# Count matrix: ScalarE makes half of the last of a block's four wide one-hots

## The chip, the cores and the metric

The kernel runs on one core of a Trainium2 chip. The time is device microseconds of one execution; before the change it is 14090.99 us, the median of 3 runs (14089.79 to 14094.15).

## The reference

A graph of 12500 nodes (16 features each) and 400000 edges, sorted by target `dst`. A first network computes per edge a small matrix from 48 edge features, applies it to the target's features, and takes the mean over the edges of each source, twice, with batch norms. A second network is three graph convolutions over the same edges:

```
h   = h @ W
msg = norm[:, None] * h[row]            # row = src and self loops, col = dst
agg = segment_sum(msg, col, N) + b      # then relu, except in the last layer
```

Both are followed by a residual and a layer norm. The sums over edges of the three convolutions are what the stage of this change prepares: since `dst` is sorted, a block of 500 neighbouring edges reaches at most 20 consecutive targets, and for every block a matrix of counts says how often source s meets target d.

## The kernel before

Its stages run one after the other, each in a scope of its own with a barrier of all engines at its end: `prepare`, `count_blocks` (the stage touched), `place_edges`, the send and bucket stages of both passes, the means and norms, and the convolutions, which multiply the count matrices with the node features (`block_sums`).

`count_blocks` has first a short part that splits each source number into a pair (`part` 0 to 124, and a rest 0 to 99), joins the rest with the target's place in its block to a `key` between 0 and 999, and gives each edge a `weight` of 1 or 256 (even or odd target, so that one 16-bit word holds two counts). Then comes the main part:

- The 400000 edges are 800 blocks (NGB) of 4 columns (TA) of 125 edges (QA); 25 blocks (CG) are a chunk, and there are 32 chunks (NCK). `over_pairs` runs chunks 0 and 1 unrolled and the other 30 in a loop over pairs, so that most waits of this stage are on values computed from the loop's register.
- VectorE (lines 1366 to 1385) copies at each change of chunk the chunk's keys, weights and parts to fixed places. For each block it makes `hot_p` (for each of 4 x 125 edges a one-hot of its part, 504 elements wide) and then four `hot_k`, one for each column t: 1000 elements (WORDS), the edge's weight where `iota_k` equals its key and 0 elsewhere, bf16. Both tiles have two slots, used in turn; VectorE waits on `made` until TensorE has finished with the block two before.
- TensorE (lines 1387 to 1402) adds for each block hot_p[t] x hot_k[t] over the four columns t, in two halves of 500 (HALF), into two PSUM banks: eight matmuls, each t after VectorE's `hot_ready`. Four pairs of banks are used in turn.
- ScalarE (lines 1404 to 1419) moves the two banks of each block to `stage`, as 16-bit integers, when TensorE has counted up `made`.
- SyncE (lines 1421 to 1431) stores `stage` once per chunk to `counts` in DRAM (a tile for each parity of the chunk). ScalarE waits at the start of a chunk until the chunk two before is stored.
- GpSimd clears the table of a later stage with 20 DMAs.

Each engine works its own instructions in the order in which they are written; there is no planner. A one-hot on ScalarE by an absolute difference and a rectified line is already made in the send stage (lines 877, 880, 890, 894). Lines 861, 864, 905 and 897 are ScalarE's other instructions there.

Of the kernel before, what the change touches and what calls it, by code (L numbers as in the profile page):

```python
# [12 lines left out]
ALU = mybir.AluOpType  # L13
ACT = mybir.ActivationFunctionType
# [27 lines left out]
QA, TA, WA = 125, 4, 20  # L42
# [3 lines left out]
CG = 25  # L46
# [3 lines left out]
WORDS = NA * WA // 2  # L50
HALF = WORDS // 2
# [17 lines left out]
def at_least(eng, sem, value):  # L69

    if not isinstance(value, int) or value > 0:
        eng.wait_ge(sem, value)
# [1188 lines left out]
def count_blocks(nc, d, k):  # L1261

    with Scope(nc, "blocks") as c:
        key = c.sb("key", [QA, NGB * TA])
        weight = c.sb("weight", [QA, NGB * TA])
        part = c.sb("part", [QA, NGB * TA])
        iota_p = c.sb("iota_p", [QA, QE], F16)
        iota_k = c.sb("iota_k", [QA, WORDS], F16)
        with Scope(nc, "places") as x:
# [12 lines left out]
            with nc.Block() as block:  # L1282
                @block.sync
                def _(sp):
                    sp.dma_start(dst[:, :], d["dst_blocks"]).then_inc(dst_in, 16)
                    sp.dma_start(src[:, :], d["src_blocks"]).then_inc(src_in, 16)
# [47 lines left out]
        key_now = c.sb("key_now", [QA, 2, CC])  # L1334
        weight_now = c.sb("weight_now", [QA, 2, CC])
        part_now = c.sb("part_now", [QA, 2, CC, 2], F16)
        hot_p = c.sb("hot_p", [QA, 2, TA, QE], BF16)
        hot_k = c.sb("hot_k", [QA, 2, TA, WORDS], BF16)
        stage = c.sb("stage", [P, 2, CG * WORDS], I16)
        ps = c.banks(8)[0]  # L1340
        cleared, now_ready, hot_ready, made, evicted, zeroed = (c.sem(x) for x in ("cleared", "now_ready", "hot_ready", "made", "evicted", "zeroed"))
        zeros = c.sb("zeros", [P, SPAN])
        stored = [c.sem(f"stored{i}") for i in range(2)]
        PAIRS = 4
# [1 line left out]
        def over_pairs(eng, step):  # L1346
            for i in range(2):
                step(0, i)
            with eng.Fori(1, NCK // 2) as s:
                for i in range(2):  # L1350
                    step(s, i)

        with nc.Block() as block:
            @block.gpsimd
            def _(pool):
                nc.gpsimd.memset(stage[96:P, :, :], 0.0).then_inc(cleared, 1)
                pool.wait_ge(cleared, 1)
                nc.gpsimd.memset(zeros[:, :], 0.0).then_inc(cleared, 1)
                pool.wait_ge(cleared, 2)
                table = d["table"][0:NA * CAP, :].rearrange("(q r) f -> q (r f)", q=P).rearrange("q (n m s) -> n q m s", n=SPANS, s=SPAN)  # L1360
                for n in range(SPANS):
                    pool.dma_start(table[n], zeros[:, :].unsqueeze(1).to_broadcast([P, NA * CAP // P * ACC_F[0] // SPANS // SPAN, SPAN])).then_inc(zeroed, 16)
                pool.wait_ge(zeroed, 16 * SPANS)

            @block.vector
            def _(v):
                def step(s, i):
                    chunk = s * 2 + i
                    cols = bass.ds(chunk * CC, CC)
                    at_least(v, made, chunk * CG - CG)  # L1370
                    nc.vector.tensor_copy(key_now[:, i, :], key[:, cols])
                    nc.vector.tensor_copy(weight_now[:, i, :], weight[:, cols])
                    nc.vector.tensor_copy(part_now[:, i, :, :], part[:, cols].unsqueeze(2).to_broadcast([QA, CC, 2])).then_inc(now_ready, 1)
                    v.wait_ge(now_ready, chunk + 1)
                    for b in range(CG):
                        slot = (i * CG + b) % 2
                        at_least(v, made, chunk * CG + b - 1)
                        nc.vector.tensor_tensor(hot_p[:, slot, :, :].rearrange("p t (l h) -> p t l h", h=2),
                                                iota_p[:, :].rearrange("p (l h) -> p l h", h=2).unsqueeze(1).to_broadcast([QA, TA, QE // 2, 2]),
                                                part_now[:, i, b * TA:(b + 1) * TA, :].unsqueeze(2).to_broadcast([QA, TA, QE // 2, 2]), ALU.is_equal)  # L1380
                        for t in range(TA):
                            col = slice(b * TA + t, b * TA + t + 1)
                            nc.vector.tensor_scalar(hot_k[:, slot, t, :], iota_k[:, :], key_now[:, i, col], weight_now[:, i, col],  # L1383
                                                    ALU.is_equal, ALU.mult).then_inc(hot_ready, 1)
                over_pairs(v, step)

            @block.tensor
            def _(pe):
                def step(s, i):
                    for b in range(CG):  # L1390
                        j = i * CG + b
                        g = s * 2 * CG + j
                        slot, bank = j % 2, j % PAIRS * 2
                        before = PAIRS if j >= PAIRS else j + 2 * CG - max(u for u in range(2 * CG) if u % PAIRS == j)
                        at_least(pe, evicted, g - before + 1)
                        for t in range(TA):
                            pe.wait_ge(hot_ready, g * TA + t + 1)
                            for half in range(2):
                                mm = nc.tensor.matmul(ps[0:QA, bank + half, 0:HALF], hot_p[:, slot, t, 0:QA], hot_k[:, slot, t, half * HALF:(half + 1) * HALF],  # L1399
                                                      start=(t == 0), stop=(t == TA - 1))  # L1400
                        mm.then_inc(made, 1)
                over_pairs(pe, step)

            @block.scalar
            def _(act):
                act.wait_ge(cleared, 2)

                def step(s, i):
                    if not isinstance(s, int) or s > 0:
                        act.wait_ge(stored[i], 16 * s)  # L1410
                    out = stage[0:QA, i, :].rearrange("p (a g w) -> p a g w", g=CG, w=WA // 2)
                    for b in range(CG):
                        j = i * CG + b
                        g = s * 2 * CG + j
                        bank = j % PAIRS * 2
                        act.wait_ge(made, g + 1)
                        nc.scalar.activation(out[:, :, b, :].rearrange("p (h a) w -> p h a w", h=2),  # L1417
                                             ps[0:QA, bank:bank + 2, 0:HALF].rearrange("p h (a w) -> p h a w", w=WA // 2), ACT.Copy).then_inc(evicted, 1)
                over_pairs(act, step)

            @block.sync
            def _(sp):
                sp.wait_ge(cleared, 2)

                def step(s, i):
                    chunk = s * 2 + i
                    sp.wait_ge(evicted, chunk * CG + CG)
                    sp.dma_start(d["counts"][bass.ds(chunk, 1)].rearrange("o p n -> (o p) n"), stage[:, i, :]).then_inc(stored[i], 16)
                over_pairs(sp, step)
                for i in range(2):  # L1430
                    sp.wait_ge(stored[i], 16 * (NCK // 2))
# [510 lines left out]
def build(nc, a, out):  # L1942

    with ExitStack() as top:
# [54 lines left out]

        prepare(nc, d, k)  # L2000
        count_blocks(nc, d, k)
        k["sums"] = sb("sums", [NP, NA, ACC_F[0]])
        with ExitStack() as inner:
# [113 lines left out]
```

## Time and profile before

| | |
|---|---|
| median of 3 runs | 14090.99 us |
| the profiled execution's own time | 14072.42 us |
| its span in the trace | 14070.7 us |
| counting stage, first hot_p to the start of the last move | 250.51 to 1981.87 us |
| VectorE busy, whole span | 70% |
| ScalarE busy, whole span | 30% |
| TensorE busy, whole span | 78% |

The profile page is one execution. "Busy" is the time in which an engine's records lie; records of neighbours on an engine can overlap, so the sum of the durations can be more than the time that passes from start to start. PE is TensorE's matmul, PEld its weight load, DVE VectorE, ACT ScalarE, POOL GpSimd, SP SyncE. L1383 is line 1383 of the kernel.

### The profile page before, as it was taken

To read this page: it belongs to the slowest core of one execution; us is meant where nothing else is said; L and a number is where in the kernel's file an instruction comes from. 1 tells how busy PE (TensorE), PEld (TensorE's weight loads), DVE (VectorE), ACT (ScalarE), POOL (GpSimd) and SP (SyncE) were. 2 spreads that over 40 slices of the span, in tenths; PEclk is the share of its full clock that TensorE was granted. 3 is DMA by queue.
4 is the path that set the end of the run, shared out by engine and by line. 5 is a ranking of instruction groups with operands and counts; after the bars stand their busy time and mean duration, and the time that the engine had idled before them with its cause. 6 is when DMAs were issued, how large, how long until landed. Compare 5 with 4: busy or idle time off the path is not lost. (4 is left out here: it accounts for less than half of the span.)

```text
span 14070.7 us, 248347 instructions
## 1 busy us (share of the span) xinstructions
PE 10970.6 (78%) x55318; PEld 6014.3 (43%) x55318; DVE 9893.7 (70%) x19805; ACT 4238.2 (30%) x11457; POOL 6126.7 (44%) x6305
## 2 busy tenths in 40 slices
PE   2999968888888888844888888888883455999755
PEld 1333325555555555543444444444443333444533
DVE  6999989888888888888777777777778623111322
ACT  1444436555555555500222222222220000000000
POOL 1000007777777777710777777777771000000000
PEclk9999986555565555566655555555555676999677
DMA  4422222222222222222111111111113474555274
GB/s 188 199 109 127 109 106 50 49 49 49 49 49 49 49 49 49 49 94 88 47 43 44 44 43 44 44 43 44 44 43 117 182 296 168 191 195 192 95 295 203
DMA packets 1036222, 1398.00 MB, mean 99 GB/s; under 512 B 523535, under 2 KB 943731, under 8 KB 980965
## 3 DMA queue, kind: packets, MB, share of 16 engines
q1 hardware_dynamic: 825548, 1262.12, 26.2%
q0 software_dynamic: 210560, 134.55, 3.5%
q8 instruction: 50, 0.82, 0.0%
q14 instruction: 64, 0.52, 0.0%
HBM read 1029.49 MB, written 366.26 MB: 99 GB/s over the span
## 5 line engine op out<-in xcount | busy, mean ns | idle before, releaser
L778 POOL DMA_INDIRECT table<-send_msg,send_idx x6250 | 5988.4, 958 | 1953.0 <-issue 1594.1
L814 PE MATMUL send_joined<-fc_w,send_hT 49*128 49x320 f32 x12500 | 4083.0, 718 | 2.7 <-issue 0.7
L1010 DVE TENSOR_REDUCE send_msg<-send_prod 128x40 f32<-128x640 f32 (+1 forms) x2500 | 2449.9, 980 | 1091.9 <-DMA table<-send_msg,send_idx 1091.9
L1001 DVE TENSOR_TENSOR send_prod<-send_joined,send_xrow 128x640 f32<-128x640 f32 x2500 | 2471.9, 989 | 252.9 <-PE send_joined L814 183.7
L814 PEld LDWEIGHTS send_joined<-fc_w,send_hT 49*128 49x128 f32 x12500 | 2161.1, 306 | 950.5 <-issue 833.3
L793 PE MATMUL send_bank<-send_ea,fc_w 128*128 128x384 f32 x2500 | 1853.3, 841 | 169.6 <-DMA send_win<-x_terms 98.8
L1496 DVE TENSOR_TENSOR aggT<-aggT,dense_bank 128x20 f32 x2400 | 422.3, 176 | 2093.7 <-DVE aggT L1496 1574.9
L1399 PE MATMUL blocks_joined<-blocks_hot_k,blocks_hot_p 125*125 125x500 bf16 x6400 | 1590.4, 391 | 227.9 <-DVE blocks_hot_k L1383 125.3
L1480 PE MATMUL dense_bank<-dense_ring,terms 125*64 125x500 fp8e4 x9600 | 1193.6, 407 | 547.6 <-DVE aggT L1496 517.1
L861 ACT ACTIVATE send_hT<-send_bank,fc_b 128x384 f32<-128x384 f32 x1250 | 721.2, 577 | 2781.4 <-PE send_bank L793 2780.9
L1383 DVE TENSOR_SCALAR blocks_hot_k<-blocks_iota_k,blocks_key_now,blocks_weight_now 125x1000 bf16<-125x1000 f16 x3200 | 1518.7, 543 | 0.0
L1417 ACT ACTIVATE blocks_stage<-blocks_joined 125x1000 int16<-125x1000 f32 x800 | 811.6, 1014 | 1096.6 <-PE blocks_joined L1399 1096.6
L1399 PEld LDWEIGHTS blocks_joined<-blocks_hot_k,blocks_hot_p 125*125 125x125 bf16 x6400 | 615.7, 135 | 1203.3 <-DVE blocks_hot_k L1383 1171.4
L1480 PEld LDWEIGHTS dense_bank<-dense_ring,terms 125*64 125x64 bf16 x9600 | 631.0, 119 | 1102.6 <-issue 761.8
L890 ACT ACTIVATE send_off_key<-iota_b,key 128x100 f32<-128x100 f32 x3125 | 898.4, 362 | 0.0
L1117 PE MATMUL bucket_bank<-bucket_planes,bucket_hot 128*128 128x96 bf16 (+1 forms) x7000 | 416.9, 236 | 584.5 <-DVE bucket_planes L1102 579.8
L798 PEld LDWEIGHTS send_bank<-send_win_q,send_hot_t 128*128 128x128 bf16 x3750 | 416.2, 135 | 935.3 <-issue 908.8
L1475 PE MATMUL dense_bank<-dense_ring,terms 125*128 125x500 fp8e4 x3200 | 704.7, 376 | 9.4 <-DMA dense_ring<-counts 9.4
L653 POOL MEMSET starts<- 1x100 f32 x1 | 0.2, 171 | 1597.0 <-POOLq L131 1597.0
L877 ACT ACTIVATE send_off_node<-send_dst_q,base_p 128x256 f32<-128x256 int32 x1250 | 626.8, 501 | 217.7 <-DMA send_win<-x_terms 101.1
L793 PEld LDWEIGHTS send_bank<-send_ea,fc_w 128*128 128x128 f32 x2500 | 589.4, 291 | 236.1 <-issue 170.1
L1848 ACT ACTIVATE gcn_hidT<-gcn_bank 64x500 f32<-64x500 f32 x25 | 14.5, 580 | 2150.5 <-PE gcn_bank L1801 2150.5
(266 smaller groups left out, 9382.0 us busy)
## 6 DMA issues: line engine op xcount, KB each, us to landing
dense_ring<-counts SPq DMA_DIRECT2D x384, 1562.5 KB
counts<-blocks_stage SPq DMA_DIRECT2D x32, 6250.0 KB
bucket_planes<-table SPq DMA_DIRECT2D x200, 560.0 KB
table<-send_msg,send_idx POOLq DMA_INDIRECT x6250
send_ea<-in_ea_t SPq DMA_DIRECT2D x1250, 72.0 KB
send_dst_q<-in_dst_rows SPq DMA_DIRECT2D x1250, 64.0 KB
send_ea<-in_ea_t SPq DMA_DIRECT2D x1250, 48.0 KB
table<-blocks_zeros POOLq DMA_DIRECT2D x20, 2800.0 KB
```

Of the source, the lines that this page charges most:

```text
L778: pool.indirect_dma_start(rows, bass.IndirectOffsetOnAxis(ap=idx[:, slot, t:t + 1], axis=0), msg[:, slot, t, at:msgw], None).then_inc(land ...
L793: nc.tensor.matmul(h_ps[:, 0:UP * P], w1[:, :], ea[:, slot, :], start=True, stop=True).then_inc(h_made, 1)
L814: nc.tensor.matmul(w_ps[:, t, 0:nin * nout], hT[own, slot, t // 2 * P:(t // 2 + 1) * P], w2[own, :], start=True, stop=True).then_inc(w_mad ...
L861: nc.scalar.activation(hT[:, slot, :], h_ps[:, 0:UP * P], ACT.Relu, bias=b1[:, 0:1]).then_inc(h_ready, 1)
L890: ins = nc.scalar.activation(off_key[:, t, :], k["iota_b"][:, :], ACT.Abs, bias=k["key"][:, bass.ds(g * T + t, 1)])
L1001: nc.vector.tensor_tensor(prod[:, lot, :, :], w_ps[:, lot, 0:nin * nout].rearrange("p t (o i) -> p t o i", i=nin), xrow[:, slot, lot, 0:ni ...
L1010: nc.vector.tensor_reduce(msg[:, slot, LOTS[n], 0:nout], prod[:, LOTS[n], :, :], AX.X, ALU.add).then_inc(sums, 1)
L1383: nc.vector.tensor_scalar(hot_k[:, slot, t, :], iota_k[:, :], key_now[:, i, col], weight_now[:, i, col], ALU.is_equal, ALU.mult).then_inc( ...
L1399: mm = nc.tensor.matmul(ps[0:QA, bank + half, 0:HALF], hot_p[:, slot, t, 0:QA], hot_k[:, slot, t, half * HALF:(half + 1) * HALF], start=(t ...
L1417: nc.scalar.activation(out[:, :, b, :].rearrange("p (h a) w -> p h a w", h=2), ps[0:QA, bank:bank + 2, 0:HALF].rearrange("p h (a w) -> p h ...
L1475: nc.tensor.matmul(bank[i][:, 0:CW], k["terms"][:, node, 0:P], counts[0:NP, a, :], start=(node == 0), stop=False, skip_group_check=True)
L1480: mm = nc.tensor.matmul(bank[i][side:side + SIDE, 0:CW], left, counts[0:NP, a, :], start=(node < 2 and layer != 1), stop=(node >= NA - 2), ...
```

## The change

ScalarE makes the upper half (500 of 1000 elements) of the hot_k of each block's last column (t = 3). With key and weight of the edge it computes |iota - key| into `off_k`, and then relu(weight - weight x |iota - key|), which is the weight where the two are equal and 0 elsewhere. VectorE makes the lower half of that hot_k and the three others whole. For ScalarE's operands VectorE copies at each change of chunk the negated keys and weights of the last columns. ScalarE makes the half of block b+1 ahead of its move of block b; at a chunk's start it makes that of block 0. TensorE waits with the last matmul of a block for `half_ready` also. The `hot_k` slot is guarded on ScalarE by `made`, `off_k` by `half_ready`.

```diff
--- before.py
+++ after.py
@@ -1338,7 +1338,11 @@
         hot_k = c.sb("hot_k", [QA, 2, TA, WORDS], BF16)
         stage = c.sb("stage", [P, 2, CG * WORDS], I16)
         ps = c.banks(8)[0]
-        cleared, now_ready, hot_ready, made, evicted, zeroed = (c.sem(x) for x in ("cleared", "now_ready", "hot_ready", "made", "evicted", "zeroed"))
+        off_k = c.sb("off_k", [QA, HALF])
+        key_away = c.sb("key_away", [QA, 2, CG])
+        weight_away = c.sb("weight_away", [QA, 2, CG])
+        cleared, now_ready, hot_ready, made, evicted, zeroed, off_ready, half_ready = (
+            c.sem(x) for x in ("cleared", "now_ready", "hot_ready", "made", "evicted", "zeroed", "off_ready", "half_ready"))
         zeros = c.sb("zeros", [P, SPAN])
         stored = [c.sem(f"stored{i}") for i in range(2)]
         PAIRS = 4
@@ -1368,6 +1372,9 @@
                     chunk = s * 2 + i
                     cols = bass.ds(chunk * CC, CC)
                     at_least(v, made, chunk * CG - CG)
+                    last = lambda t: t[:, cols].rearrange("q (b t) -> q b t", t=TA)[:, :, TA - 1]
+                    nc.vector.tensor_scalar(key_away[:, i, :], last(key), -1.0, None, ALU.mult)
+                    nc.vector.tensor_scalar(weight_away[:, i, :], last(weight), -1.0, None, ALU.mult)
                     nc.vector.tensor_copy(key_now[:, i, :], key[:, cols])
                     nc.vector.tensor_copy(weight_now[:, i, :], weight[:, cols])
                     nc.vector.tensor_copy(part_now[:, i, :, :], part[:, cols].unsqueeze(2).to_broadcast([QA, CC, 2])).then_inc(now_ready, 1)
@@ -1380,7 +1387,8 @@
                                                 part_now[:, i, b * TA:(b + 1) * TA, :].unsqueeze(2).to_broadcast([QA, TA, QE // 2, 2]), ALU.is_equal)
                         for t in range(TA):
                             col = slice(b * TA + t, b * TA + t + 1)
-                            nc.vector.tensor_scalar(hot_k[:, slot, t, :], iota_k[:, :], key_now[:, i, col], weight_now[:, i, col],
+                            mine = slice(0, HALF if t == TA - 1 else WORDS)
+                            nc.vector.tensor_scalar(hot_k[:, slot, t, mine], iota_k[:, mine], key_now[:, i, col], weight_now[:, i, col],
                                                     ALU.is_equal, ALU.mult).then_inc(hot_ready, 1)
                 over_pairs(v, step)
 
@@ -1396,6 +1404,8 @@
                         for t in range(TA):
                             pe.wait_ge(hot_ready, g * TA + t + 1)
                             for half in range(2):
+                                if t == TA - 1 and half == 1:
+                                    pe.wait_ge(half_ready, g + 1)
                                 mm = nc.tensor.matmul(ps[0:QA, bank + half, 0:HALF], hot_p[:, slot, t, 0:QA], hot_k[:, slot, t, half * HALF:(half + 1) * HALF],
                                                       start=(t == 0), stop=(t == TA - 1))
                         mm.then_inc(made, 1)
@@ -1409,13 +1419,34 @@
                     if not isinstance(s, int) or s > 0:
                         act.wait_ge(stored[i], 16 * s)
                     out = stage[0:QA, i, :].rearrange("p (a g w) -> p a g w", g=CG, w=WA // 2)
-                    for b in range(CG):
+                    chunk = s * 2 + i
+                    act.wait_ge(now_ready, chunk + 1)
+
+                    def half_hot(b):
+
+                        j = i * CG + b
+                        g = s * 2 * CG + j
+                        col = b * TA + TA - 1
+                        at_least(act, half_ready, g)
+                        nc.scalar.activation(off_k[:, :], iota_k[:, HALF:WORDS], ACT.Abs, bias=key_away[:, i, b:b + 1]).then_inc(off_ready, 1)
+                        act.wait_ge(off_ready, g + 1)
+                        at_least(act, made, g - 1)
+                        nc.scalar.activation(hot_k[:, j % 2, TA - 1, HALF:WORDS], off_k[:, :], ACT.Relu, scale=weight_away[:, i, b:b + 1],
+                                             bias=weight_now[:, i, col:col + 1]).then_inc(half_ready, 1)
+
+                    def move(b):
+
                         j = i * CG + b
                         g = s * 2 * CG + j
                         bank = j % PAIRS * 2
                         act.wait_ge(made, g + 1)
                         nc.scalar.activation(out[:, :, b, :].rearrange("p (h a) w -> p h a w", h=2),
                                              ps[0:QA, bank:bank + 2, 0:HALF].rearrange("p h (a w) -> p h a w", w=WA // 2), ACT.Copy).then_inc(evicted, 1)
+                    half_hot(0)
+                    for b in range(CG):
+                        if b + 1 < CG:
+                            half_hot(b + 1)
+                        move(b)
                 over_pairs(act, step)
 
             @block.sync
```

## Rows read from the trace of the kernel before

**Rows 1.** The page: busy time, and the span in 40 slices.
```profile
PE 10970.6 (78%) x55318; PEld 6014.3 (43%) x55318; DVE 9893.7 (70%) x19805; ACT 4238.2 (30%) x11457; POOL 6126.7 (44%) x6305
...
DVE  6999989888888888888777777777778623111322
```

**Rows 2.** Groups, 250 to 1985: busy us, mean ns | idle before.
```profile
L1383 DVE TENSOR_SCALAR blocks_hot_k<-blocks_iota_k,blocks_key_now,blocks_weight_now 125x1000 bf16<-125x1000 f16 x3200 | 1518.7, 543 | 0.0
L1417 ACT ACTIVATE blocks_stage<-blocks_joined 125x1000 int16<-125x1000 f32 x800 | 811.6, 1014 | 1096.6 <-PE blocks_joined L1399 1096.6
L1399 PEld LDWEIGHTS blocks_joined<-blocks_hot_k,blocks_hot_p 125*125 125x125 bf16 x6400 | 615.7, 135 | 1203.3 <-DVE blocks_hot_k L1383 1171.4 <-issue 31.8
```

**Rows 3.** Timeline, one block: start us, us, engine.
```profile
999.97 0.41 DVE L1378 TENSOR_TENSOR blocks_hot_p<-blocks_iota_p,blocks_part_now 125x504 bf16<-125x504 f16 x1
...
1000.30 1.88 DVE L1383 TENSOR_SCALAR blocks_hot_k<-blocks_iota_k,blocks_key_now,blocks_weight_now 125x1000 bf16<-125x1000 f16 x4
...
1002.10 0.41 DVE L1378 TENSOR_TENSOR blocks_hot_p<-blocks_iota_p,blocks_part_now 125x504 bf16<-125x504 f16 x1
...
1002.91 1.01 ACT L1417 ACTIVATE blocks_stage<-blocks_joined 125x1000 int16<-125x1000 f32 x1 [1.11 <-PE blocks_joined L1399]
```

**Rows 4.** Timeline of the stage's start.
```profile
250.51 0.42 DVE L1378 TENSOR_TENSOR blocks_hot_p<-blocks_iota_p,blocks_part_now 125x504 bf16<-125x504 f16 x1
...
253.16 0.23 PEld L1399 LDWEIGHTS blocks_joined<-blocks_hot_k,blocks_hot_p 125*125 125x125 bf16 x1 [0.19 <-issue]
...
255.13 1.01 ACT L1417 ACTIVATE blocks_stage<-blocks_joined 125x1000 int16<-125x1000 f32 x1 [180.44 <-PE blocks_joined L1399]
...
256.68 0.40 DVE L1378 TENSOR_TENSOR blocks_hot_p<-blocks_iota_p,blocks_part_now 125x504 bf16<-125x504 f16 x1
...
257.69 0.19 PEld L1399 LDWEIGHTS blocks_joined<-blocks_hot_k,blocks_hot_p 125*125 125x125 bf16 x2 [0.69 <-DVE blocks_hot_k L1383]
...
260.19 0.40 DVE L1378 TENSOR_TENSOR blocks_hot_p<-blocks_iota_p,blocks_part_now 125x504 bf16<-125x504 f16 x1
```

**Rows 5.** Timeline of the stage's end.
```profile
1981.87 1.01 ACT L1417 ACTIVATE blocks_stage<-blocks_joined 125x1000 int16<-125x1000 f32 x1 [1.11 <-PE blocks_joined L1399]
...
2000.26 0.35 SPq L645 DMA_DIRECT2D sort_src<-in_src_pos  x1
```

**Rows 6.** Timeline of a change of chunk.
```profile
525.39 0.21 DVE L1371 COPY blocks_key_now<-blocks_key 125x100 f32 x1
...
526.03 0.42 DVE L1378 TENSOR_TENSOR blocks_hot_p<-blocks_iota_p,blocks_part_now 125x504 bf16<-125x504 f16 x1
```

**Rows 7.** Groups of ACT by shape, the whole span.
```profile
L890 ACT ACTIVATE send_off_key<-iota_b,key 128x100 f32<-128x100 f32 x3125 | 898.4, 362 | 0.0
...
L861 ACT ACTIVATE send_hT<-send_bank,fc_b 128x384 f32<-128x384 f32 x1250 | 721.2, 577 | 2781.4 <-PE send_bank L793 2780.9 <-issue 0.2
...
L880 ACT ACTIVATE send_hot_t<-send_off_node 128x256 bf16<-128x256 f32 x1250 | 520.7, 417 | 39.7
L894 ACT ACTIVATE send_hot_b<-send_off_key 128x500 bf16<-128x500 f32 x625 | 387.4, 620 | 19.8
...
L864 ACT ACTIVATE send_xrow<-send_bank 128x80 f32<-128x80 f32 x625 | 142.6, 228 | 2.9 <-PE send_bank L801 1.9 <-issue 1.0
...
L270 ACT ACT_TABLE_LOAD x1 | 1.3, 1283 | 0.8 <-PEq L2110 0.8
```

**Rows 8.** Timeline of ACT in the send stage.
```profile
4004.88 0.42 ACT L880 ACTIVATE send_hot_t<-send_off_node 128x256 bf16<-128x256 f32 x1
4005.20 1.44 ACT L890 ACTIVATE send_off_key<-iota_b,key 128x100 f32<-128x100 f32 x5
```

**Rows 9.** Line 890, and waits of ACT, whole span.
```profile
L890 ACTq FUSED_REGOPS  x3075: 46/46/51, 2123.0 to 5993.8; - x193
...
ACT send_off_node L877 <- issue: 37.8, 123, 0.5
```

**Rows 10.** Stretch: us, busy PE, PEld, DVE, ACT, POOL; granted clock.
```profile
500.00:1900.00 1400.00, 1291.01 (x5195) 496.83 (x5194) 1396.80 (x3325) 658.41 (x649) 0.00 (x0) 1.00 0.28 119
```

## The prediction

> **What bounds the kernel now.** I read the page's busy shares first [rows 1]: VectorE (DVE) is at 9 tenths from the second slice to the fifth, which is the counting stage that the change touches. In that stage the granted clock of TensorE is 1.00 [rows 10], its level of 2.4 GHz. Then the groups of that stage [rows 2]: 3200 hot_k of 543 ns on DVE with no idle time before them, 6400 weight loads, one for each matmul, on TensorE (PE), which stand idle 1171.4 us for DVE's one-hots, and 800 moves of 1014 ns on ACT, which stands idle 1096.6 us for PE. No group of the stage has ACT as its releaser. DVE is the bound, and ACT is free for 1.11 us ahead of each move.
>
> The timeline gives the beat [rows 3]. A block goes from one hot_p to the next in 2.13 us (999.97 to 1002.10): 0.33 for hot_p and 0.45 for each of four hot_k. The records are 0.41 and 0.53 us long because neighbours overlap; the beat goes by starts. ACT's move starts 0.73 us after the block's last hot_k ends (1002.18 to 1002.91), and two matmuls lie in this.
>
> The stage runs from its first hot_p at 250.51 to its last move at 1981.87 [rows 4, 5], 1731.4 us. Of this 800 x 2.13 are 1704; 31 changes of chunk cost 0.64 us each (525.39 to 526.03) [rows 6], 20 us; the rest, about 8 us, is the start, where hot_p starts are 3.5 us apart while POOL issues its table transfers. Behind the last move come SP's store and a barrier, and the next stage starts at 2000.26. Nothing of the next stage runs beside this one, so what the stage gains or loses goes whole into the time.
>
> **The change, part by part.**
>
> *DVE, less work.* One of four hot_k is 500 elements wide instead of 1000. No row has a 500-wide one of this kind; its step is between 0.225 (all proportional) and 0.45 us (nothing saved). DVE's block then takes 1.90 to 2.13 us; I take 2.00, as some of a step is fixed. Two negated copies of 25 strided elements per chunk are at most like the copy of line 1371, 0.21 us [rows 6]: 0.42 a chunk, 13 us over the stage. All this counts only if DVE stays the bound.
>
> *ACT, more work.* ACT gets an Abs and a Relu of 500 elements per block, in front of each move. The same pair already runs in the send stage [rows 7, 8], so I price it there.
> - Slope: Relu of 256 elements takes 417 ns, of 500 takes 620 (scale and bias immediate): 0.832 ns an element, and 204 ns at none.
> - Abs with a bias read from a tile: 362 ns for 100 elements, so 362 + 400 x 0.832 = 695 for 500, and 279 at none. A tile operand therefore costs 75 ns. From PSUM the copy of 80 elements takes 228, which gives 481 for 384, and the Relu with a tile bias takes 577: 96 ns. I take 86.
> - The new Relu has two tile operands, scale and bias: 620 + 2 x 86 = 792 ns. No row has two. The bounds are 620 (both free) and 620 + 2 x 96 = 812.
> - The Relu waits on a semaphore for its own Abs. In the send stage that leaves 32 ns idle before the Relu (39.7 us over 1250; 19.8 over 625, there with a second wait behind the first, as here). So Abs to Relu takes 695 + 32 = 727 ns.
> - Where nothing is waited for, the next ACTIVATE starts about 95 ns before the end of the last (4004.88 to 4005.20 behind a 417 ns Relu) [rows 8]. So Relu to move takes 697, and move to Abs 1014 - 95 = 919.
>
> ACT's beat: 0.727 + 0.697 + 0.919 = 2.343 us. In plain words, 1.11 us were free and 1.42 come in. The beat is over DVE's at either of its bounds, so ACT is the new bound and DVE's saving buys nothing; DVE will sit idle 0.2 to 0.4 us a block.
>
> The row says that a tile operand costs 75 to 96 ns. The Trainium skill (ScalarE: Activation LUTs, section What ACT_TABLE_LOAD costs) puts an ACTIVATE with immediates at 186 ns + 0.833 ns an element, each pointer operand at 93 more and the overlap of neighbours at 93. By it the three steps would be an estimated 0.729, 0.696 and 0.921, 2.346 us in all, where the rows give 2.343. The same page (Rules for kernel authors) wants relu on VectorE, since that is up to three times faster per element in bf16; in the trace DVE makes 1000 elements in a step of 0.45 us and ACT needs two passes of 500 for half of that, so the trace agrees.
>
> *New waits.* There are four.
> - ACT's Abs waits for the previous Relu, which is older than a move: nothing.
> - ACT's Relu waits for the matmuls of two blocks earlier, since it writes their slot. Those matmuls ended a beat before: nothing. Moves queue behind this wait, and SP's store behind the moves.
> - PE waits for the half before its last matmul of a block. From then to the move is at most the 0.73 us of [rows 3]. The move of this block comes only behind the move of the block before (0.92), so ACT doesn't see it. PE's next seven matmuls need about 7 x 0.21 us (half of the 0.42 us, 0.19 idle and 0.23 busy, at which the stage's first weight loads follow each other [rows 4]) and are done before the next half arrives, 2.34 later.
> - DVE may fill a slot when PE is done with it: made(g-1) to the one-hots of g+1 is 2.0 us, and PE's end 0.73 more; 2.7 us against two beats of 4.7.
> At a change of chunk ACT waits for the new keys. DVE is ahead of ACT by then, so its 0.64 us (now at most 1.06) is hidden and ACT's sum stays whole. The stores (one per 25 blocks) get 58 us each instead of 54, and ACT never waited for them.
>
> *Function switches.* Relu, Abs, Copy and Sqrt all run in the trace with one table load in all [rows 7]: nothing.
>
> *Start.* The first move can't start before about 255.1, as now, since the first block's one-hots and matmuls take so long [rows 4]; ACT's first four activations end at about 253.4: 1.7 us lost. Then come about four blocks in which DVE needs some 3.1 us (3.5 less half of a slowed step of 0.8) while ACT needs 2.34: 3 us. Sum 5 us.
>
> *Sum.* First hot_p to last move: 800 x 2.343 - 0.9 + 5 = 1878.5 us, against 1731.4: +147 us. The profiled execution took 14072.4 us (span 14070.7) and so becomes 14219; the median of the three runs is 18.6 us above it, 14091.0, and becomes **14238 us**. A difference of 0.2% (28 us) is about what can be told from none.
>
> **The forecast's own range.** Low: tile operands at 75 ns, no gap before the Relu, overlap 100 ns: 0.695 + 0.670 + 0.914 = 2.279, stage +95, 14186. High: the register arithmetic of two waits (46 ns each [rows 9]) is exposed in each block: 2.43, stage +217, 14308.
>
> **Rivals.**
> 1. *DVE stays the bound; faster.* Place: ACT's three instructions. If they fit into DVE's 2.00 us, the stage gains 800 x 0.13 - 13, about 91: 14000. The deciding point is 1.08 us for the added pair; the rows give 1.42. For it: ACT is busy only 30% of the span and 47% of the stage [rows 1, 10]. Against it: every ACTIVATE row. 4%.
> 2. *Nearly even.* Both tile operands of the Relu are free: beat 2.343 - 0.172 = 2.171, stage +9: 14100. For it: no row has this form. Against it: one operand costs 75 to 96 in two places. 5%.
> 3. *ACT's sequencer becomes a cost.* Each block has four waits on values computed in a register. In the send stage the Abs behind several such waits stands idle 123 times with "issue" as the cause, 0.31 us on the mean and 0.5 at most [rows 9]. If 0.3 is exposed in every block: 2.64, stage +387: 14478. Against it: it occurs behind short instructions, while here a 1.0 us move covers the Abs, and the same pair has 32 ns. 8%.
> 4. *TensorE's clock falls.* PE will pause for the half in every block. At the lower level a matmul takes 0.42 us (the weight load at 253.16 [rows 4]; 500 columns in it are the 1.2 GHz level) and a block 3.34, stage about +965: 15056. Against it: at 257.69 two weight loads take 0.19 us together instead of 0.42 apart, which is the 2.4 GHz level, though blocks were then 3.5 us apart and PE had work for less of the time than it will have; later the granted clock was 1.00 throughout [rows 10]. 3%.
> 5. *The turn through PE is exposed*: ACT's move waits 0.73 us for the half just written, in every block: 3.07, +580: 14820. It would need the move of the same block right behind its Relu, and the order has another move between. 2%.
>
> **From cases to numbers.** The forecast has 78%. Range 14180 to 14315: it holds the forecast's range with a little on either side and leaves out rivals 1 to 5 (22%, of which 2 lies 80 us below). Faster 0.04 (rival 1), within 0.2% 0.05 (rival 2), slower 0.91 (the rest).
>
> **What would show it.** ACT near 99% busy between 250 and 2128, its Relu near 790 ns and Abs near 695; the largest wait of the stage no longer PE for DVE but PE for ACT's line of the Relu, and DVE idle on PE; move starts 2.34 us apart; everything behind the stage later by 147 us and unchanged in length. A beat under 2.2 us, ACT idle before its moves, or a granted clock under 1 would make the prediction wrong.

## The result, and the profile after

The changed kernel takes 14232.94 us (median of 4 runs, 14228.35 to 14233.17), the kernel before, run beside it, 14091.74: ratio 1.0099, 95% interval 1.0082 to 1.0117. That is 141 us slower. Forecast were 147 us and 14238.

The page after answers to [rows 1]. ScalarE (ACT) is at 9 tenths in slices two to six, the counting stage; before it had 4 there, and 3 in the last of them. The last line is that of the kernel before:

```profile
PE 10896.6 (77%) x55318; PEld 6222.0 (44%) x55318; DVE 9858.7 (69%) x19869; ACT 5264.7 (37%) x13057; POOL 6144.6 (43%) x6305
...
DVE  6999888888888888889677777777778722211222
ACT  2999994555555555520222222222220000000000
...
ACT  1444436555555555500222222222220000000000
```

The groups of the stage, 250 to 2135 us, answer to [rows 2] (busy us, mean ns | idle before, releaser). Line 1431 is the new Abs, 1434 the new Relu, 1443 the move, 1391 VectorE's (DVE) hot_k:

```profile
L1391 DVE TENSOR_SCALAR blocks_hot_k<-blocks_iota_k,blocks_key_now,blocks_weight_now 125x1000 bf16<-125x1000 f16 x2400 | 1152.5, 536 | 0.0
...
L1443 ACT ACTIVATE blocks_stage<-blocks_joined 125x1000 int16<-125x1000 f32 x800 | 791.3, 993 | 3.4 <-PE blocks_joined L1409 3.4
L1434 ACT ACTIVATE blocks_hot_k<-blocks_off_k,blocks_weight_now,blocks_weight_away 125x500 bf16<-125x500 f32 x800 | 642.8, 804 | 27.9
L1431 ACT ACTIVATE blocks_off_k<-blocks_iota_k,blocks_key_away 125x500 f32<-125x500 f16 x800 | 556.6, 696 | 176.9 <-DVE blocks_part_now L1380 175.9
L1385 DVE TENSOR_TENSOR blocks_hot_p<-blocks_iota_p,blocks_part_now 125x504 bf16<-125x504 f16 x800 | 336.4, 420 | 180.3 <-PE blocks_joined L1409 172.0
L1391 DVE TENSOR_SCALAR blocks_hot_k<-blocks_iota_k,blocks_key_now,blocks_weight_now 125x500 bf16<-125x500 f16 x800 | 325.9, 407 | 0.0
```

Before the change ACT stood idle 1096.6 us ahead of its moves; now it is 3.4. DVE had no idle time; now it waits 172.0 us for TensorE (PE), because PE waits for ACT. The waits of the same stretch (us in total, times, longest) say so in that order:

```profile
PEld blocks_joined L1409 <- ACT blocks_hot_k L1434: 672.3, 759, 1.8
PE blocks_joined L1409 <- ACT blocks_hot_k L1434: 334.3, 757, 1.3
...
DVE blocks_hot_p L1385 <- PE blocks_joined L1409: 172.0, 625, 1.1
```

One block in the timeline answers to [rows 3] (start us, us, engine). From Abs to Abs it is 2.33 us, and ACT's three steps, from start to start, are 0.73, 0.71 and 0.89; the only gap in them is the 0.03 us ahead of the Relu.

```profile
1001.07 1.46 PEld L1409 LDWEIGHTS blocks_joined<-blocks_hot_k,blocks_hot_p 125*125 125x125 bf16 x8 [0.87 <-ACT blocks_hot_k L1434]
...
1001.54 0.42 DVE L1385 TENSOR_TENSOR blocks_hot_p<-blocks_iota_p,blocks_part_now 125x504 bf16<-125x504 f16 x1 [0.24 <-PE blocks_joined L1409]
1001.82 0.70 ACT L1431 ACTIVATE blocks_off_k<-blocks_iota_k,blocks_key_away 125x500 f32<-125x500 f16 x1
...
1002.55 0.80 ACT L1434 ACTIVATE blocks_hot_k<-blocks_off_k,blocks_weight_now,blocks_weight_away 125x500 bf16<-125x500 f32 x1
1003.26 0.99 ACT L1443 ACTIVATE blocks_stage<-blocks_joined 125x1000 int16<-125x1000 f32 x1
...
1004.15 0.70 ACT L1431 ACTIVATE blocks_off_k<-blocks_iota_k,blocks_key_away 125x500 f32<-125x500 f16 x1
```

The stage's end answers to [rows 5]. The first hot_p starts at 250.80, the last of the two moves here at 2123.84: 1873.0 us, against 1731.4 before. The next stage starts 142.0 us later than before (2000.26).

```profile
2122.94 1.89 ACT L1443 ACTIVATE blocks_stage<-blocks_joined 125x1000 int16<-125x1000 f32 x2
...
2142.22 0.35 SPq L645 DMA_DIRECT2D sort_src<-in_src_pos  x1
```

The two profiled executions differ by 160 us, 18 more than this. The 18 lie behind the stage: from the next stage's first DMA to the end it is 12088.9 us here and 12070.4 before. They are no part of the change. The kernel with ScalarE's work alone (below) takes 12071.9 there, and runs of the kernel before, beside later kernels, differ by more (14069.5 to 14099.8). The medians differ by 141, and so does the stage.

### The profile page after: what moved, and what is told of

It reads as the page before. It is cut to its first block and busy times, and to the rows that moved or that the text cites. A ratio compares the mean times of both kernels' runs of the same rounds, so it can differ in the third digit from the quotient of the medians.

```text
span 14231.1 us, 251680 instructions
## 1 busy us (share of the span) xinstructions
PE 10896.6 (77%) x55318; PEld 6222.0 (44%) x55318; DVE 9858.7 (69%) x19869; ACT 5264.7 (37%) x13057; POOL 6144.6 (43%) x6305
## 5 line engine op out<-in xcount | busy, mean ns | idle before, releaser
L1409 PE MATMUL blocks_joined<-blocks_hot_k,blocks_hot_p 125*125 125x500 bf16 x6400 | 1525.8, 380 | 434.0 <-ACT blocks_hot_k L1434 334.3
L1391 DVE TENSOR_SCALAR blocks_hot_k<-blocks_iota_k,blocks_key_now,blocks_weight_now 125x1000 bf16<-125x1000 f16 (+1 forms) x3200 | 1411.1, 504 | 0.0
L1409 PEld LDWEIGHTS blocks_joined<-blocks_hot_k,blocks_hot_p 125*125 125x125 bf16 x6400 | 827.1, 136 | 1133.6 <-ACT blocks_hot_k L1434 672.3
L897 ACT ACTIVATE send_msg<-label 128x5 f32 (+1 forms) x625 | 131.8, 211 | 1544.0 <-DMA table<-send_msg,send_idx 1544.0
```

Source lines behind the costliest of these rows:

```text
L1391: nc.vector.tensor_scalar(hot_k[:, slot, t, mine], iota_k[:, mine], key_now[:, i, col], weight_now[:, i, col], ALU.is_equal, ALU.mult).the ...
```

## The experiments

The theory: each engine has a beat of its own, ACT 2.33 us and VectorE 2.00, and the longer one counts. Two kernels below (VectorE's saving alone and the Relu with immediates) make other counts. The program has a general branch for inputs that its dense counts don't fit, and these two go through it, 492,800 and 492,893 us in all; of them only the counting stage is read, from first hot_p to the start of the last move.

### VectorE's saving alone

```diff
+                nc.vector.memset(hot_k[:, :, TA - 1, HALF:WORDS], 0.0)
...
-                                if t == TA - 1 and half == 1:
-                                    pe.wait_ge(half_ready, g + 1)
...
-                    half_hot(0)
                     for b in range(CG):
-                        if b + 1 < CG:
-                            half_hot(b + 1)
                         move(b)
```

> The change's saving by itself: VectorE makes only the lower half of a block's last hot_k, ScalarE makes nothing of it (the upper half of that one-hot stays 0, so these edges are missing from the counts), TensorE doesn't wait for it. Theory (VectorE sets the beat unless ScalarE is slower; a 500-wide hot_k ends 129 ns earlier than a 1000-wide one): beat 2.13 - 0.13 = 2.00 us, stage 1731 - 104 + 6 for the two negated copies = 1633, time 14092 - 98 = 13994. Rival (a hot_k's step is fixed): beat 2.13, time 14098. Rival (the step is proportional): beat 1.91, 13918.

The stage ran from 250.46 to 1884.34: 1633.9 us, 97.5 less than before, where 1633 was expected. Its timeline (start us, us, engine) has DVE's hot_p 2.00 us apart, with ACT waiting before each move:

```profile
1001.17 0.42 DVE L1385 TENSOR_TENSOR blocks_hot_p<-blocks_iota_p,blocks_part_now 125x504 bf16<-125x504 f16 x1
...
1002.09 1.01 ACT L1442 ACTIVATE blocks_stage<-blocks_joined 125x1000 int16<-125x1000 f32 x1 [0.98 <-PE blocks_joined L1408]
...
1003.17 0.42 DVE L1385 TENSOR_TENSOR blocks_hot_p<-blocks_iota_p,blocks_part_now 125x504 bf16<-125x504 f16 x1
```

So half the width saves 0.13 of the step of 0.45 us. The change could have won about 98 us, had the half that VectorE gives up cost no other engine's time.

### ScalarE's work alone

```diff
+        spare_k = c.sb("spare_k", [QA, 2, HALF], BF16)
...
-                            mine = slice(0, HALF if t == TA - 1 else WORDS)
+                            mine = slice(0, WORDS)
...
-                        nc.scalar.activation(hot_k[:, j % 2, TA - 1, HALF:WORDS], off_k ...
+                        nc.scalar.activation(spare_k[:, j % 2, :], off_k ...
```

> The change's added ScalarE work by itself: VectorE makes all four hot_k whole again; ScalarE makes its half all the same but into a tile that nothing reads, and TensorE waits for it as in the changed kernel. Theory (ScalarE's line of three instructions is the whole bound, VectorE's saving buys nothing): beat 2.33 as in the changed kernel, VectorE at 2.13 of it, time 14233 within 10. Rival (VectorE's work still counts beside it, by the slots or by shared ports): beat 2.46, 14337.

14213.73 us against 14073.2 of the kernel before run beside it: +140.5 us, ratio 1.0099 (1.0082 to 1.0116), the same as the whole change. The stage takes 1872.8 us, against 1873.0. (The absolute time stands 19 us under the expected one since the kernel before does so too.) In its groups DVE still waits a little, 19.4 us for PE, with its full load:

```profile
L1386 DVE TENSOR_TENSOR blocks_hot_p<-blocks_iota_p,blocks_part_now 125x504 bf16<-125x504 f16 x800 | 336.6, 421 | 81.9 <-PE blocks_joined L1410 19.4
```

The change's whole loss is ACT's added work, and the work taken from DVE is worth nothing beside it.

### The Relu with immediates

```diff
-... ACT.Relu, scale=weight_away[:, i, b:b + 1],
-                                             bias=weight_now[:, i, col:col + 1]) ...
+... ACT.Relu, scale=-1.0,
+                                             bias=1.0) ...
```

> The changed kernel with scale -1 and bias 1 as immediates in ScalarE's Relu instead of two tile operands (that half's counts lose their weights). Theory (the two operands cost 804 - 620 = 184 ns and all of it is on the path): beat 2.33 - 0.184 = 2.146, stage 1873 - 147 = 1726, time 14086, that of the kernel before. Rival (the waits between ScalarE and TensorE hold the beat up as well): beat over 2.2, over 14130. Rival (operands cost nothing, the Relu is long for another reason): 14233.

The stage ran from 250.4 to 1977.4: 1727.0 us, 146 less than with tile operands, against 147 expected. The Relu takes 620 ns instead of 804, and ACT's other two steps stay as they were:

```profile
L1431 ACT ACTIVATE blocks_off_k<-blocks_iota_k,blocks_key_away 125x500 f32<-125x500 f16 x800 | 558.1, 698 | 176.7 <-DVE blocks_part_now L1380 175.7
L1434 ACT ACTIVATE blocks_hot_k<-blocks_off_k 125x500 bf16<-125x500 f32 x800 | 496.1, 620 | 26.6
```

ACT is still the longer one, 2.15 us a block against VectorE's 2.00, and DVE's waits for PE shrink from 172.0 to 14.1 us. Two operands cost 184 ns together, 92 each if they cost the same, and all of it lies on the path: 800 x 0.184 is 147. In the prediction 86 was taken from bounds of 75 and 96.

### The move right behind its own half

```diff
-                    half_hot(0)
                     for b in range(CG):
-                        if b + 1 < CG:
-                            half_hot(b + 1)
+                        half_hot(b)
                         move(b)
```

> The changed kernel with ScalarE's order half(b), move(b) instead of half(b+1), move(b). Theory (the other order hides TensorE's last matmul behind the move of the block before): each move now waits for it; 0.73 us from one-hot to move before the change less one matmul of 0.21 is 0.52, and 0.09 of overlap is lost, so beat 2.33 + 0.61 = 2.94, time 14233 + 490 = 14720. Rival (ScalarE's busy time is all that counts, the order doesn't): 14233.

14710.19 us, 637 over the kernel before and 496 over the one with ScalarE's work alone, which ran on the same chip; 490 was expected. The beat is 2.96 (1000.69 to 1003.65). The order of the change hides the 0.51 us in the brackets, in which the move waits for PE, and about 0.1 of overlap between Relu and move:

```profile
1000.69 1.01 ACT L1443 ACTIVATE blocks_stage<-blocks_joined 125x1000 int16<-125x1000 f32 x1 [0.51 <-PE blocks_joined L1409]
...
1001.60 0.70 ACT L1431 ACTIVATE blocks_off_k<-blocks_iota_k,blocks_key_away 125x500 f32<-125x500 f16 x1
1002.33 0.80 ACT L1434 ACTIVATE blocks_hot_k<-blocks_off_k,blocks_weight_now,blocks_weight_away 125x500 bf16<-125x500 f32 x1
...
1003.65 1.01 ACT L1443 ACTIVATE blocks_stage<-blocks_joined 125x1000 int16<-125x1000 f32 x1 [0.51 <-PE blocks_joined L1409]
```

### A narrower tail

```diff
+TAIL = 320
...
-                            mine = slice(0, HALF if t == TA - 1 else WORDS)
+                            mine = slice(0, WORDS - TAIL if t == TA - 1 else WORDS)
...
-                        nc.scalar.activation(off_k[:, :], iota_k[:, HALF:WORDS], ACT.Abs ...
+                        nc.scalar.activation(off_k[:, :], iota_k[:, WORDS - TAIL:WORDS], ACT.Abs ...
...
-                        nc.scalar.activation(hot_k[:, j % 2, TA - 1, HALF:WORDS], off_k ...
+                        nc.scalar.activation(hot_k[:, j % 2, TA - 1, WORDS - TAIL:WORDS], off_k ...
```

> The changed kernel with ScalarE making the last 320 instead of 500 of the 1000 elements, VectorE the first 680. Theory (each engine has its own beat and the longer one counts): ScalarE 2.33 - 2 x 180 x 0.833 ns = 2.03 us, VectorE 2.13 - 0.64 x 0.13 = 2.05; VectorE is just the longer: stage 800 x 2.05 + 31 x 0.84 + 8 = 1672, 60 us less than before the change. Rival (two engines so near each other with two slots between them delay one another): beat 2.1 or more, 15 us or less gained. Rival (a short ACTIVATE pays a fixed price that the model lacks): slower than before.

14032.72 us, ratio 0.9955 (0.9942 to 0.9969): faster than the kernel before. The stage went from 250.48 to 1921.93, 1671.5 us; 1672 was expected. From 500 to 1600 us (busy PE, PEld, DVE, ACT, POOL) DVE is full and ACT at 96%. Neither holds the other up noticeably: between 260 and 1900 us DVE has no wait at all, and ACT's waits for PE are some 34 us in the stage:

```profile
500.00:1600.00 1100.00, 1037.08 (x4231) 434.32 (x4229) 1097.42 (x2750) 1060.62 (x1588) 0.00 (x0) 1.00 0.28 122
```

With 180 elements fewer on ACT the sign of the change turns. The idea was sound and its size was not.

### Whole one-hots in some of the blocks

```diff
+OWN = (1, 3, 6, 8, 11, 13, 16, 18, 21, 23)
...
+                            if t == TA - 1 and b in OWN:
+                                continue
...
-                        nc.scalar.activation(hot_k[:, j % 2, TA - 1, HALF:WORDS], off_k ...
+                        nc.scalar.activation(hot_k[:, j % 2, TA - 1, :], off_k ...
...
-                        if b + 1 < CG:
+                        if b + 1 in OWN:
                             half_hot(b + 1)
```

The diff is that of 10 of 25; 8 of 25 has OWN = (1, 4, 7, 10, 13, 16, 19, 22).

> ScalarE makes the whole last one-hot (1000 elements, an Abs and a Relu) of 8 of each 25 blocks, every third one, ahead of the move of the block before; VectorE makes all the others whole. Theory (the pair's fixed price is paid once for 1000 elements, and VectorE saves a whole step of 0.45): per chunk VectorE 25 x 2.13 - 8 x 0.45 + 0.84 = 50.5 us, ScalarE 25 x 0.90 + 8 x 2.27 = 40.7; stage 32 x 50.5 + 8 = 1624, 107 us less than before the change. Rival (the burst makes ScalarE late for the block, 0.2 us each): 256 x 0.2 = 51 of it lost, 56 gained.

> The same with 10 of each 25 blocks, two and three blocks apart in turn. Theory: per chunk VectorE 25 x 2.13 - 10 x 0.45 + 0.84 = 49.6 us, ScalarE 25 x 0.90 + 10 x 2.27 = 45.2; stage 32 x 49.6 + 8 = 1595, 136 us less than before the change. Rival (where two of them are two blocks apart ScalarE needs 4.1 us in the 3.9 that VectorE gives it and is late by 0.2 us or more for each): 64 of it lost, 72 gained, no better than 8 of 25.

8 of 25: 14021.75 us, ratio 0.9949 (0.9935 to 0.9962). 10 of 25: 13994.37 us, ratio 0.9926 (0.9913 to 0.9940). Both are faster than the kernel before, 10 more so than 8, but the stages took 1657.6 and 1634.1 us, 34 and 39 over what the beats give. Not all of the gain in these medians is the kernels' own: eight of the nine runs of the kernel before beside them took 14092.9 to 14099.8 us and one 14070.8, as long as the traced one. Trace against trace 10 of 25 wins 97.3 us in the stage, and loses 23.5 again behind it (12093.9 us from the next stage's first DMA to the end, against 12070.4); 8 of 25 wins 73.7 and loses 23.6.

The burst of the rivals doesn't explain the missing time in the stage: in DVE's waits of 10 of 25, from 260 to 1900 us, PE has 6.7 us and "issue" 28:

```profile
DVE blocks_part_now L1387 <- issue: 24.8, 14, 1.9
DVE blocks_hot_p L1392 <- PE blocks_joined L1418: 6.7, 13, 0.7
DVE blocks_key_away L1383 <- issue: 3.2, 6, 2.1
```

That is once in nearly each of the 15 turns of the loop, at a change of chunk. In 8 of 25 it is at another line, 1385, 14 times, 27.0 us. The DMA view of 500 to 1600 us shows transfers of instructions in both kernels (queue, kind: packets, MB, share), and none in the narrower tail nor in the kernels before and after:

```profile
q14 instruction: 55, 0.45, 0.1%
```

No view shows whose instructions these are.

### The same program in another place

Two kernels move VectorE's code. The first puts semaphore increments ahead of the loop, the second one-element clears at the end of each chunk.

```diff
+                for n in range(100):
+                    v.sem_inc(shift, 1)
                 over_pairs(v, step)
```

```diff
+                    for n in range(10):
+                        nc.vector.memset(pad[:, n:n + 1], 0.0)
```

> 10 whole one-hots of 25 blocks as before, with 100 semaphore increments that nothing waits for put into VectorE's program ahead of the stage's loop, which move the loop's code and add nothing to it. The run of 10 of 25 stood at 1634 us for the stage where 1595 were expected; 28 of the 39 are VectorE idle for 'issue', about 1.9 us once in each turn of the loop, with instruction transfers in the loop that the kernels without this idle time don't show. Theory (VectorE's program is fetched again in every turn, depending on where its code lies): the idle time goes, stage 1634 - 28 = 1606, time 28 less than that of 10 of 25, about 0.9905 of the kernel before. Rival (the idle time comes from the waits or the work in the loop): it stays, 0.9926.

> 10 whole one-hots of 25 blocks with ten one-element clears at the end of each chunk in VectorE's program, about 0.06 us each, 0.6 us a chunk and 19 us over the stage. By the theory of the code's place the loop is 20 instructions longer and moved by 20 as well: the 1.9 us per turn go or stay with the place; where they stay, stage 1634 + 19 = 1653, where they go, 1625. By the rival (waits or work in the loop) they stay: 1653.

Shifted: the stage took 1598.1 us (250.4 to 1848.5; 1606 was expected by the theory), and DVE waited 0.5 us for "issue" in it where it had waited 28. So the idle time doesn't come from the work in the loop, which is the same. But the kernel took 14074.24 us, ratio 1.0000 (0.9991 to 1.0010), where 0.9905 was expected: everything gained was lost again in the convolutions, where line 1539 adds the products up. Its waits over the whole span, in shifted, in 10 of 25 as it was, and in the kernel before:

```profile
DVE aggT L1539 <- issue: 254.2, 133, 6.8
```

```profile
DVE aggT L1536 <- issue: 86.0, 77, 1.3
```

```profile
DVE aggT L1496 <- issue: 40.1, 34, 1.3
```

Padded: 13938.75 us, ratio 0.9905 (0.9888 to 0.9921), the best of all kernels here, though it computes ten useless clears a chunk. Its stage took 1597.5 us (250.2 to 1847.7). Neither 1653 nor 1625 had come: besides the idle time nearly all of the clears' expected price was gone too, since seven of them lie in 0.11 us:

```profile
553.68 0.11 DVE L1403 MEMSET blocks_pad<- 125x1 f32 x7
```

The later stages of padded take 12072.0 us from the next stage's first DMA to the end, as in the kernel before (12070.4), and line 1539 waits 40.1 us for "issue" as there; in shifted they take 12208.0. Over the whole span the instruction queue q14 carried 64 packets in the kernel before, 205 in 10 of 25, 345 in shifted and 65 in padded:

```profile
q14 instruction: 65, 0.53, 0.0%
```

In the loop of the counting stage shifted has the same 55 packets as 10 of 25 and next to no idle time, so the transfers don't always cost. What decides whether they do is open, and so is which lengths and places of code bring them. Shifted and padded ran on another chip than 10 of 25, which was not run again beside them; that the chip has a part in the difference was not tested.

## Why the prediction was right

- *The bound and its move.* As forecast, ACT became the bound, PE's longest wait is for the Relu, DVE stands idle on PE (0.24 us in the block shown; 0.2 to 0.4 forecast), and ACT is busy for 1378 of the 1400 us from 500 to 1900. ScalarE's work alone gives the same time as the whole change, which shows that DVE's saving buys nothing.
- *The beat.* 2.33 us against 2.343. Abs to Relu 0.73 (0.727), Relu to move 0.71 (0.697), move to Abs 0.89 (0.919). Abs was 696 ns (695). Two small errors cancel in part, which is luck: the Relu took 804 ns instead of 792, since an operand costs 92 and not 86, and the move 993 instead of 1014, which I had carried over unchanged. What is left of them, 0.013 us a block, is 10 us in the sum.
- *The Trainium skill.* ScalarE: Activation LUTs, section What ACT_TABLE_LOAD costs, has 93 ns for each pointer operand; the 184 ns between the Relu's two forms agree with it. Its 93 ns of overlap between neighbours agree also: Relu to move was 0.71 with a Relu of 804 ns, an overlap of 94.
- *The new waits.* ACT waits 3.4 us for PE in the whole stage. That the order covers the turn through PE was named (rival 5), at 0.73 us a block and 580 us over the forecast; turned round, it showed as a wait of 0.51 and 496 us. The 32 ns before the Relu carried over from the send stage (27.9 us over 800, 35 ns each).
- *The change of chunk and the start.* 1873.0 us less 800 x 2.33 leaves 9, where 5 less 0.9 were in the sum. Some 6 of the 9 are the changes of chunk, which the prediction took as hidden: moves 25 blocks apart are 58.40 and 58.48 us apart in turn, and 25 x 2.33 is 58.25. There ACT makes two pairs with no move between, so the second Abs waits for the Relu just ahead of it, 0.84 us from start to start, where a move follows in 0.71. "ACT's Abs waits for the previous Relu: nothing" holds for the other blocks only. These 6 us and the 10 too many of the beat cancel in part once more:

```profile
547.58 0.80 ACT L1434 ACTIVATE blocks_hot_k<-blocks_off_k,blocks_weight_now,blocks_weight_away 125x500 bf16<-125x500 f32 x1
548.42 0.71 ACT L1431 ACTIVATE blocks_off_k<-blocks_iota_k,blocks_key_away 125x500 f32<-125x500 f16 x1
```

- *VectorE's price*, which the sum did not need, was picked at 2.00 between 1.90 and 2.13 with no row for it; it measured 2.00, and that is luck.
- *The rivals.* Faster was to hold if the added pair took under 1.08 us; it took 1.44. Free operands, rival 2, fell with 184 ns. The sequencer's cost on ACT, rival 3, did not appear. TensorE's clock, rival 4, did not fall: the granted clock stayed at 1.00, the level of 2.4 GHz, from 500 to 1900 us with PE pausing in every block. The granted clock alone is weak evidence here, since it reads 1.00 also from 250 to 262 us of the kernel before, where the prediction took matmuls 0.42 us apart as the lower level. The block shown settles it: its eight weight loads lie in 1.46 us, some 0.2 each.

## What to carry to other kernels

Work moved to an engine that is idle half of the time is free only up to the idle time in each beat (the time in which the engine does one block, from start to start): here 1.11 us were free and 1.44 came in. Compare beat with beat, from start to start, with the operands' form in the price, and then choose the size at which the two beats meet: 320 instead of 500 elements turned a loss of 141 us into a gain of 62. Where an instruction's fixed price is large, give it fewer and larger pieces: one whole one-hot in 10 of 25 blocks did better than a part of one in each (stage 1634.1 us against 1671.5).

## What the runs showed that was not expected

- The place of VectorE's code seems to matter. Ten useless instructions a chunk made the kernel 56 us faster (13994.37 to 13938.75; in the traces 59, of which 37 in the stage and 22 behind it), and a hundred ahead of the loop made it 80 slower (to 14074.24; in the traces 36 won in the stage and 114 lost behind it), with the same useful work in both. "issue" as a releaser, beside transfers on the instruction queue within a loop, is the sign to look for; a change of a kernel's text in one stage came with over 100 us in stages that it doesn't touch.
- The move takes 1014 ns where ACT had stood waiting for it and 993 where it follows without a gap: 1014 in the kernel before, 1015 with VectorE's saving alone and 1014 with the move right behind, which all wait; 993, 993 and 996 in the changed kernel, with ScalarE's work alone and with immediates, which don't. No experiment asked why.
- DVE's hot_k takes 0.45 us at 1000 elements and 0.32 at 500: if the step is a straight line in the width, more than half of it at 500 is independent of width. The narrower tail bears the line out: with 680 elements the step is 0.08 us shorter than with 1000, with 500 it is 0.13.
